# Second expert stage: outputs of two groups in one block, behind eight units of the first layer

### What is the reference?

```python
def _L1_ffn_ref(x, Wr, br, ln_g, ln_b, W1, b1, W2, b2):
    ...
    logits = xt @ Wr + br
    probs = jax.nn.softmax(logits, axis=-1)
    top_p, top_idx = jax.lax.top_k(probs, TOP_K)
    weights = top_p / top_p.sum(axis=-1, keepdims=True)
    ...
    xn = (xt - mu) * jax.lax.rsqrt(var + LN_EPS)
    xe = xn[None, :, :] * ln_g[:, None, :] + ln_b[:, None, :]
    h = jax.nn.gelu(jnp.einsum('end,edh->enh', xe, W1) + b1[:, None, :], approximate=False)
    y = jnp.einsum('enh,ehd->end', h, W2) + b2[:, None, :]
    y_tok = jnp.transpose(y, (1, 0, 2))
    sel = jnp.take_along_axis(y_tok, top_idx[:, :, None], axis=1)
    out = (weights[:, :, None] * sel).sum(axis=1)
```

### Which lines change?

In the second expert stage the products with `w_out` of two groups are issued together, after units 10, 18, 26 and 2 of the next sample, instead of those of one group after every fourth unit from 2 on. VectorE's weighing and GpSimd's adding follow in twos at units 11, 19, 27 and 3. `hidden` has 16 slots instead of 8. Some of the hung-on steps move by one to two units; the turning of x (2), its halves (3, 4), the router (6), the search for the two experts (8 to 10), the tanh and the gates (12, 13) stay. The number of `h_bank` banks stays four.

```diff
-    ring = 8
+    ring = 16 if gelu else 8
...
-        at_add, at_sum, at_centre, at_square, at_variance, at_norm = 9, 12, 13, 15, 17, 20
+        at_add, at_sum, at_centre, at_square, at_variance, at_norm = 10, 13, 14, 16, 18, 20
         at_turn, at_high, at_router, at_top, at_tanh, at_gates = 2, (3, 4), 6, (8, 9, 10, 10), 12, 13
-        at_half, at_residual, at_channels, at_last, at_last_residual, at_columns = 22, 23, 27, 6, 7, 19
+        at_half, at_residual, at_channels, at_last, at_last_residual, at_columns = 24, 25, 28, 8, 9, 19
...
                     k = u - (upp + lag + 1)
...
-                    if k % upp == 0 and not (first if k < 0 else tail):
-                        add_pair(i, k // upp)
+                    those = [k // upp] if not gelu and k % upp == 0 else []
+                    if gelu and k % 8 == 4:
+                        those = [k // 4 - 1, k // 4]
+                    if not (first if k < 0 else tail):
+                        for g in those:
+                            add_pair(i, g)
...
-                    if u == 10 and gelu and not first:
+                    if u == 12 and gelu and not first:
                         y_to_channels(i - 1, 1 - q, half - 1 + q, 1)
...
-                    those = [k // upp] if gelu and k % upp == 0 else []
+                    those = [k // 4 - 1, k // 4] if gelu and k % 8 == 4 else []
...
-                        if u == 8 and gelu:
+                        if u == 10 and gelu:
                             copy_x(i + 1, 1 - q)
...
                     k = u - (upp + lag)
-                    if gelu and k % upp == 0 and not (first if k < 0 else tail):
-                        outputs(i, k // upp)
+                    if gelu and k % 8 == 4 and not (first if k < 0 else tail):
+                        for g in (k // 4 - 1, k // 4):
+                            outputs(i, g)
...
-                    if u == 9 and gelu and not first:
+                    if u == 11 and gelu and not first:
                         turn_y(i - 1, 1 - q, 1)
```

More of the change, by code:

```diff
@@ L408, in sample @@
             def sample(i, q, half, first, left, tail=False):
-                for u in range(11 if tail else ups):
+                for u in range(13 if tail else ups):
                     if not tail:
                         unit(i, u)
-                    if u == 10 and gelu and not first:
+                    if u == 12 and gelu and not first:
                         y_to_channels(i - 1, 1 - q, half - 1 + q, 1)
@@ L587, in sample @@
             def sample(i, q, half, first, left, tail=False):
-                for u in range(10 if tail else ups):
+                for u in range(12 if tail else ups):
                     if not gelu and not tail:
```

### Where does the old version spend its time?

One profiled execution on the slowest core, in us unless ns is written; L12 is line 12 of the kernel. 1 busy time (PEld: TensorE's weight loads), 2 busy tenths in 40 slices (PEclk: granted clock), 3 DMA queues, 4 the chain that ended last, 5 costly groups with the idle time before them and its releaser, 6 DMA issues. The chain is left out here.

```text
span 3726.1 us, 81271 instructions
## 1 busy us (share of the span) xinstructions
PE 3527.4 (95%) x27552; PEld 1471.3 (39%) x27552; DVE 2571.6 (69%) x4657; ACT 1818.6 (49%) x3213; POOL 1691.6 (45%) x1762
## 2 busy tenths in 40 slices
PE   5999969999999999999997699999599999999999
PEld 3555533333333333333332344444233333333333
DVE  5888858888888888888886466666355555555553
ACT  3555534444444444444443232322266666776665
POOL 4555524444444444444443333332255555555553
PEclk9999989999999999999999899999799999999999
DMA  2111125444444444444443577776344433334432
GB/s 67 51 52 56 49 72 121 108 115 111 108 115 111 113 111 111 112 112 110 113 104 85 90 120 117 116 121 111 87 92 94 94 86 85 86 90 94 94 88 56
DMA packets 244203, 356.38 MB, mean 96 GB/s; under 512 B 131248, under 2 KB 138288, under 8 KB 243376
## 3 DMA queue, kind: packets, MB, share of 16 engines
q1 hardware_dynamic: 239408, 345.65, 41.8%
q10 hardware_dynamic: 4608, 8.39, 0.8%
HBM read 308.09 MB, written 45.83 MB: 95 GB/s over the span
## 5 line engine op out<-in xcount | busy, mean ns | idle before, releaser
L341 POOL TENSOR_TENSOR F_total<-F_total,F_weighted 128x512 f32<-128x512 f32 x640 | 814.4, 1272 | 1107.5 <-DVE F_weighted L563 741.8
L699 PE MATMUL F_h_bank<-F_xs,F_w_hi 128*128 128x512 f16 x3072 | 1170.8, 381 | 18.9 <-DVE F_hidden L542 18.9
L700 PE MATMUL F_h_bank<-F_xs,F_w_lo 128*128 128x512 f16 x3072 | 1166.9, 380 | 0.0
L710 PE MATMUL F_o_bank<-F_hidden,F_w_out 128*64 128x512 f32 x4096 | 992.5, 605 | 0.8 <-ACT F_hidden L402 0.8
L406 ACT ACTIVATE F_silu<-F_h_bank 128x512 f32<-128x512 f32 x1024 | 604.2, 596 | 795.5 <-PE F_h_bank L700 789.2
L542 DVE TENSOR_TENSOR F_hidden<-F_silu,F_h_bank 128x512 f32<-128x512 f32 x1024 | 682.2, 684 | 179.7 <-ACT F_silu L406 175.3
L402 ACT ACTIVATE F_hidden<-F_h_bank,F_b 128x512 f32<-128x512 f32 x1024 | 638.1, 686 | 300.2 <-PE F_h_bank L700 297.6
L699 PEld LDWEIGHTS F_h_bank<-F_xs,F_w_hi 128*128 128x128 f16 x3072 | 301.6, 98 | 611.4 <-issue 209.4
L1551 DVE TENSOR_TENSOR C_products<-C_y_bank,C_t 128x512 f32<-128x512 f32 x512 | 318.0, 684 | 225.0 <-PE C_y_bank L1613 225.0
L710 PEld LDWEIGHTS F_o_bank<-F_hidden,F_w_out 128*64 128x64 f32 x4096 | 248.2, 136 | 511.6 <-issue 418.0
L700 PEld LDWEIGHTS F_h_bank<-F_xs,F_w_lo 128*128 128x128 f16 x3072 | 301.1, 98 | 272.5 <-issue 2.5
(11 more groups left out here) (173 smaller groups left out, 3809.5 us busy)
## 6 DMA issues: line engine op xcount, KB each, us to landing
F_gate_bc<-gate_rows SPq DMA_DIRECT2D x768, 256.0 KB, 6.5
C_windows<-padded SPq DMA_DIRECT2D x256, 152.0 KB, 5.7
A_x_cm<-in_x SPq DMA_DIRECT2D x64, 128.0 KB, 2.7
A_x_half<-in_x SPq DMA_DIRECT2D x64, 128.0 KB, 2.6
rows<-A_out SPq DMA_DIRECT2D x32, 256.0 KB, 2.0
F_x_ln<-rows SPq DMA_DIRECT2D x32, 256.0 KB, 11.5
F_x<-rows SPq DMA_DIRECT2D x32, 256.0 KB, 7.1
rows<-F_y SPq DMA_DIRECT2D x32, 256.0 KB, 7.5
```

Source lines behind the costliest of these rows:

```text
L341: nc.gpsimd.tensor_tensor(total[:, c, :], total[:, c, :], weighted[:, k % 2, :], ALU.add).then_inc(added, 1)
L699: nc.tensor.matmul(dst, w_hi[m][:, w:w + 128], cols, start=True, stop=False)
L700: nc.tensor.matmul(dst, w_lo[m][:, w:w + 128], cols, start=False, stop=True).then_inc(h2_ready if m else h1_ready, 1)
L710: last = nc.tensor.matmul(o_bank[64 * e:64 * e + 64, g % 2, :], w_out[:, column(u), :], hidden[:, u % ring, :], start=n < 2, stop=n >= upp ...
```

### What were the times without the change?

| what | value |
|---|---|
| time, median of 3 runs | 3726.62 us (3725.21 to 3729.73) |
| profiled execution | 3727.9 us, its span 3726.1 us, clock 0.98 |
| TensorE busy over the span | 3527.4 us (95%) |
| second expert stage, 2800 to 3600 us: TensorE | 800.00 of 800 us, clock 1.00 |
| same stretch: ScalarE, VectorE, GpSimd | 556.57, 419.52, 430.20 us |
| GpSimd waiting before the adds (L341), whole span | 1107.5 us, most of it for VectorE |
| DMA busy share in the same stretch | 0.40 |

### What did the forecast say?

TensorE was taken as the bound of the second expert stage. Router 1.9 plus banks 1.2 minus gain 1.0 gave 2.1 us a sample, times 31 about 65 us: 3726.6 becomes 3790 us, range 3745 to 3830 us.

### Faster or slower?

Slower: a run takes 1.6% more time than it did.

The changed kernel takes 3788.02 us (median of 4 runs, 3787.17 to 3789.12) against 3725.91 us before: a ratio of 1.0164 (95% interval 1.0151 to 1.0177), 62.1 us slower. Up to the second expert stage the stretches of both traces agree. From 2800 to 3600 us TensorE is now busy for 751.65 of 800 us at a clock of 0.99; before it was 800.00 at 1.00. The product of the stage's gates marks one sample: it returns every 33.82 us (2949.01, 2982.83), before every 32.08 us.

What follows compares the result with a forecast made beforehand.

Steps and rivals of the forecast that it cites:

- What bounds the stage: Second expert stage, about 32 us a sample: TensorE never waits in the rows, so it is the bound.
- The gain: TensorE's output blocks: four instead of eight switches save 0.8 us a sample, transposes perhaps 0.2 us, together 1.0 us.
- The router: Router products at unit 6: TensorE waits 1.9 us a sample for x's low halves, whose 4.2 us chain does not shorten.
- The banks: Bursts of eight units on four banks: about 0.5 us waiting in two of four bursts, with restarts 1.2 us a sample.
- The others' slack: Weighing and adding in doubled groups: VectorE and GpSimd have slack for them; no size given.
- The other side: Split of x and ScalarE's other work fall into output blocks; only switches count, 31 x 1.0 us: 3695 us; faster 0.09.
- The sixteen slots: Slots of `hidden`, sixteen after the change: they remove no wait that shows.

### Why was the prediction right, and where its terms were off?

The main cause of the 62.1 us is the router's wait. The change took an output block of 1.87 us and the turning of a total out from between the turning of x (unit 2) and the router products (unit 6), while ScalarE's and VectorE's split of x into high and low halves kept its length of 4.2 us from the start of the turning. TensorE now stands 2.04 us before the router in every sample, 61 us in the 30 samples behind the first. The other terms nearly cancel: 24 us of waits for `h_bank` banks and 9 us of a lower clock against a gain of 33 us. Moving the turning and the split ahead by one unit, so that they fall into the output block, brought the kernel from 3788.0 to 3722.9 us: more than the whole loss.

- **What bounds the stage.** Said: TensorE, which never waits, so that every wait put into its program is paid in full. Right: 800.00 of 800 us busy before, 751.65 after.
- **The gain.** Said: four switches fewer save 0.8 us and the transposes 0.2 us a sample. The rows of the changed kernel give 0.9 and 0.15 us. With all of TensorE's waits removed the kernel took 3692.55 us, 32.7 us under the 3725.24 us of the kernel before on the same chip, or 1.02 us in each of 32 samples.
- **The router.** Said: the chain of 4.2 us, less the turning and the four units that are left beside it, makes TensorE wait 1.9 us a sample; it is 2.04 us.
- **The banks.** Said: 1.2 us a sample, for about 0.5 us in two of the four bursts of eight units, and restarts of 0.1 us. Two bursts it was, each with a turned output between its Gelus, but this term was too large: 0.41 and 0.38 us, 0.8 us a sample with the restarts in it. With ScalarE's square and turned outputs moved out of the bursts these waits fell to almost nothing, though the time stayed at 3788.7 us, as a wait for GpSimd's adds and more time at the lower clock came in their place.
- **The clock.** Not foreseen at all. Behind the router's wait the granted clock falls to 1.2 GHz in six samples, each about 1.6 us longer for it: about 9 us in all. That it nearly makes up for the bank term, 0.4 us a sample or 12 us too large, is luck, and the agreement of 3790 with 3788 us is better than the steps were.
- **The others' slack.** Said: VectorE and GpSimd have slack for doubled groups. In the changed kernel no such wait shows, but the slack was thin. Before one of a sample's two totals GpSimd's adds ended at 3019.06 us, 0.36 us ahead of its turning at 3019.42 us. Before the other they ended 3.15 us ahead (3000.73 against 3003.88 us), 2.04 us of it the router's wait: with x turned a unit earlier, this wait was gone, VectorE made the halves of x ahead of its weighing, and TensorE stood 0.36 us before that total. GpSimd's busy share (402 of 800 us) had not told this; only the order of the steps does.
- **The other side.** Named as the strongest way to a faster kernel: the split of x falls into the output block and ScalarE's other work too, 3695 us. These two moves alone were not enough: they took 3723.98 us, as TensorE then stood 1.0 us a sample before the two totals, for GpSimd's adds. With the totals turned a unit later as well it took 3692.55 us.
- **The sixteen slots.** Said: they remove no wait that shows. In the kernel before, ScalarE's waits before its Gelus were for filled banks (222.1 of 224.5 us from 2800 to 3600 us), and none shows for a slot. Whether eight slots would do in the new order was not tried.

### What carries over to other kernels?

When blocks of work on the bounding engine are merged, list what used to run beneath each removed block: a chain on other engines that was hidden there keeps its length, and its consumer is now reached sooner. Hang the start of the chain in front of a merged block and its end behind it. And read a run's rows before its time: moving only ScalarE's square and turned outputs removed the waits for banks and left the time at 3788.7 us, and both moves together removed both waits and stopped at 3724 instead of the 3692 us aimed at, each time because TensorE then waited for GpSimd's adds, and in the first also because its clock fell more often.

### What did the runs show of the hardware?

TensorE's granted clock fell from 2.4 to 1.2 GHz behind a wait of 1.88 us before the router, in a sample of 33.8 us of which the engine was busy for 31.7. It did so in some samples only: in six of the changed kernel, mostly every fifth, and in ten, about every third, when ScalarE's square and turned outputs were moved and a sample took 33.62 us with an equally long wait. All sixteen falls began within 1 us of the router's start, behind its wait, and were over within 4 us of it; while they lasted the half products stood 0.43 instead of 0.22 us apart, and the samples took mostly 1.5 to 1.7 us more. In the three runs where x was turned a unit earlier and TensorE's waits were 0.55 us or shorter, all samples after the first had 1.00. Why only some of the equal waits were followed by a fall is not shown.

The Trainium skill (TensorE: Matmul & The Clock Gate, section "HAM oscillation — how this bites in real kernels") describes idle gaps between bursts of matmuls after which the next burst starts at the low clock, in its kernel every time. The traces agree in that the low clock follows a gap, here one of 1.88 us, and differ in how often: six of the changed kernel's samples.
